# A graph network's last edge sum as a fifth dense product, its bytes read through the transposing DMA

## The diff under test

The gather pass of L2, its end gathers and dst_by_src are removed. Instead the table (now formed in AG, after Hn) is written to memory and read back with two neighbouring nodes per partition (block K of a pair holds the even or the odd nodes), and is split into three bf16 terms. SP then issues transposing DMAs over adj seen as 16-bit pairs: each turns up to 1,792 source rows by 128 pairs (256 bytes a row) into 128 partitions by 1,792 pairs, in three buffers. ScalarE or VectorE casts every other byte of a pair buffer to a bf16 tile. A first pass over the 98 destination blocks forms the sums of the 7 x 128 virtual rows, which are turned and split into terms too; then seven groups of 1,792 sources take 98 such tiles and 7 tiles that VectorE forms as one-hots, which bring each virtual row's sum to its own source. The L3 network runs beside the groups, two of its blocks in each, and each group's final sums follow while the next runs.

```diff
+        UE = LAYERS * NJ // (2 * GT)
+        FIN = [TT[2], REST[1]]
+        Z3S = OHf[:, 0:GT * (3 * AD + 1)]
+        RAWP = [AGB[:, i * QW:(i + 1) * QW].bitcast(U16) for i in range(3)]
+        RINGE = [AGB[:, (3 + i) * QW:(4 + i) * QW].bitcast(BF16) for i in range(NR - 1)]
+        RINGE.append(RING[NR - 1])
+        srel = sb("srel", [P, NV])
+
+        TILE = [(0, K) for K in range(NJ)] + [(g + 1, K) for g in range(NJ // (2 * GT)) for K in range(NJ + NV)]
+        FIRST = {t: n for n, t in enumerate(TILE)}
+        ON_ACT = [K < NJ and n % 8 in (0, 2, 3, 5, 7) for n, (_, K) in enumerate(TILE)]
+        RE = UE * AB
+        A_AT = [NA * (RE // NR + 1) + sum(ON_ACT[:n + 1]) for n in range(len(TILE))]
+        D_AT = [ND * (RE // NR + 1) + n + 1 - sum(ON_ACT[:n + 1]) for n in range(len(TILE))]
+        PAIR = [(g, m) for g in range(NJ // (2 * GT) + 1) for m in range(NJ // 2)]
+        assert RE % NR == 0 and NP % (2 * P) == 0
+
+        def pair_tiles(b):
+            g, m = PAIR[b]
+            return FIRST[g, 2 * m], FIRST[g, 2 * m + 1]
+
+        def v_of(lo, hi, h):
+            return PS[:, 6 * 512:7 * 512].rearrange("p (b h d) -> p h b d", b=4, h=2)[:, h, 0:hi - lo, :]
+
+        def pair_of(n):
+            g, K = TILE[n]
+            return g * (NJ // 2) + K // 2
...
             table_out(1)
-            gather_pass(same_src, order_idx, runs, N4, NIT)
-            for i in range(4):
-                sp.wait_ge(sem(f"runs_out{i}"), 16 * NIT * 3)
-            sp.wait_ge(sem("carry_used"), 1)
-            carry_in(CR[:, :], dbc(runs[H - 1:H, 0:D], P), 0)
-
-            for s in range(NG2):
-                sp.wait_ge(sem("x_ready"), s + 1)
-                sp.dma_start(out[:, s * GW2:(s + 1) * GW2],
-                             X[:, s * GW2:(s + 1) * GW2]).then_inc(sem("out"), 16)
+
+            sp.wait_ge(sem("table_out"), TP + 16)
+            sp.dma_start(AG.rearrange("p (m y) -> p m y", y=2 * D), table.rearrange("(m p e) d -> p m (e d)", p=P, e=2)).then_inc(sem("pair_table"), 16)
+
+            def out_rows(g):
+                sp.wait_ge(sem("x_ready"), g + 1)
+                sp.dma_start(out[:, g * GW2:(g + 1) * GW2], X[:, g * GW2:(g + 1) * GW2]).then_inc(sem("out"), 16)
+
+            sp.wait_ge(sem("table_out"), TP + 16)
+            sp.wait_ge(sem("terms"), UE + NG2)
+            for b, (g, m) in enumerate(PAIR):
+                if b >= 3:
+                    for n in pair_tiles(b - 3):
+                        if ON_ACT[n]:
+                            sp.wait_ge(sem("conv_a"), A_AT[n])
+                        else:
+                            sp.wait_ge(sem("conv_d"), D_AT[n])
+                rows = adj_pairs[NP:NP + NV * P, m * P:(m + 1) * P] if g == 0 else adj_pairs[(g - 1) * 2 * QW:g * 2 * QW, m * P:(m + 1) * P]
+                sp.dma_start_transpose(RAWP[b % 3][:, 0:rows.shape[0]].unsqueeze(1), rows).then_inc(sem(f"ring_in{b % 3}"), 16)
+                if m == NJ // 2 - 1 and g >= 2:
+                    out_rows(g - 2)
+            out_rows(NG2 - 1)
...
-            gather_pass("fwd", N4 - NCH, 16 * NIT, 32, TP + 16)
-            runs_done(3)
-            pool.wait_ge(*dve_at("he_ready"))
-            ends(AG, runs64, endrow[1], 2 * NG)
...
-            gather_pass(N4, NIT, beside=mlp)
+            def turned(g):
+
+                pe.wait_ge(sem("zl_ready"), (LAYERS + 2) * NG2 + g + 2)
+                for b in range(GT):
+                    o = 6 * 512 + b * P
+                    t = pe.transpose(PS[:, o:o + P], ZL[g % 2][:, b * P:(b + 1) * P], ident[:, :])
+                t.then_inc(sem("xl"), 1)
+
+            def made(n):
+                if ON_ACT[n]:
+                    pe.wait_ge(sem("conv_a"), A_AT[n])
+                else:
+                    pe.wait_ge(sem("conv_d"), D_AT[n])
+
+            pe.wait_ge(sem("terms"), UE + NG2)
+            for K in range(NJ):
+                n = FIRST[0, K]
+                made(n)
+                for t in range(3):
+                    for h, c, w in ((0, 0, 512), (1, 512, NV * P - 512)):
+                        m = pe.matmul(PS[h * D:(h + 1) * D, 0:w], TERMS[t][:, K * D:(K + 1) * D], RINGE[n % NR][:, c:c + w],
+                                      start=K == 0 and t == 0, stop=K == NJ - 1 and t == 2, skip_group_check=True)
+                m.then_inc(sem("ring_free"), 1)
+
+            for g in range(NG2):
+                for K in range(NJ + NV):
+                    n = FIRST[g + 1, K]
+                    r = K // NR
+                    if K % NR == 0:
+                        if r == 2 and g:
+                            turned(g - 1)
+                        if r == 2 and g == 0:
+                            pe.wait_ge(sem("zl_ready"), (LAYERS + 2) * NG2 + 1)
+                            for b in range(4):
+                                t = pe.transpose(PS[:, 6 * 512 + b * P:6 * 512 + (b + 1) * P], ZL[0][:, b * P:(b + 1) * P], ident[:, :])
+                            t.then_inc(sem("vt_t"), 1)
+                        for m in range(2):
+                            for i in range(3):
+                                if r == MLP_AT[m] + 2 * i:
+                                    mlp(g * 2 + m, i)
+                    made(n)
+                    stat = (lambda t: TERMS[t][:, K * D:(K + 1) * D]) if K < NJ else (lambda t: VT3[:, t, (K - NJ) * D:(K - NJ + 1) * D])
+                    products(stat, RINGE[n % NR], 2 * ((g + 1) % 2) * 512, 0, K == 0, K == NJ + NV - 1).then_inc(sem("ring_free"), 1)
+            turned(NG2 - 1)
...
-            gather_pass(N4 - NCH, 2 * NIT, beside=mlp)
+            act.wait_ge(sem("pair_table"), 16)
+            for g in range(NG2 + 1):
+                if g < NG2:
+                    act.copy(cols(TERMS[0], g), cols(AG, g)).then_inc(sem("hi"), 1)
+                if g >= 1:
+                    act.wait_ge(sem("rest"), UE + g)
+                    act.copy(cols(TERMS[1], g - 1), REST[(g - 1) % 2]).then_inc(sem("mid"), 1)
+
+            def evacuate(g):
+
+                act.wait_ge(sem("ring_free"), RE + NR + FIRST[g + 1, NJ + NV - 1] + 1)
+                if g >= 2:
+                    act.wait_ge(sem("xl"), NG2 + g - 1)
+                o = 2 * ((g + 1) % 2) * 512
+                act.copy(ZL[g % 2], PS[:, o:o + QW]).then_inc(sem("zl_ready"), 1)
+
+            def virtual_sums():
+
+                act.wait_ge(sem("ring_free"), RE + NR + NJ)
+                act.wait_ge(sem("zl_clear"), 1)
+                act.copy(ZL[0][0:D, 0:4 * P], PS[0:D, 0:4 * P])
+                act.copy(ZL[0][D:P, 0:3 * P], PS[D:P, 0:3 * P]).then_inc(sem("zl_ready"), 1)
+
+            def virtual_split():
+
+                act.wait_ge(sem("vt_t"), 1)
+                for lo, hi, h in ((0, 4, 0), (4, NV, 1)):
+                    t = act.activation(blocks(VT3[:, 0, :])[:, lo:hi, :], v_of(lo, hi, h), ACT.Copy, scale=float(FULL))
+                t.then_inc(sem("vt_hi"), 1)
+                act.wait_ge(sem("vt_rest"), LAYERS + 1)
+                act.copy(VT3[:, 1, :], VR[:, :]).then_inc(sem("vt_mid"), 1)
+
+            for n, (g, K) in enumerate(TILE):
+                if ON_ACT[n]:
+                    b = pair_of(n)
+                    act.wait_ge(sem(f"ring_in{b % 3}"), 16 * (RE // NR + b // 3 + 1))
+                    act.wait_ge(sem("ring_free"), RE + n + 1)
+                    raw = RAWP[b % 3].bitcast(U8).rearrange("p (s e) -> p s e", e=2)
+                    w = NV * P if g == 0 else 2 * QW
+                    act.copy(RINGE[n % NR][:, 0:w], raw[:, 0:w, K % 2]).then_inc(sem("conv_a"), 1)
+                r = K // NR
+                if g and K % NR == NR - 1:
+                    if r == 0:
+                        if g == 1:
+                            virtual_sums()
+                        else:
+                            evacuate(g - 2)
+                    if g == 1 and r == 3:
+                        virtual_split()
+                    for m in range(2):
+                        for i in range(2):
+                            if r == MLP_AT[m] + 2 * i:
+                                mlp((g - 1) * 2 + m, i)
+            evacuate(NG2 - 1)
...
-            project(QE, make_e, lambda g: dve.tensor_scalar(group(T, g), zo, 1.0, None, ALU.mult))
-            dve.sem_inc(sem("t_ready"), 1)
-
             then(dve.tensor_tensor(v3(Hn), bc(vin[:, :], [P, NJ, D]), rowbc(w1row[:, :], NJ), ALU.mult))
             then(dve.scalar_tensor_tensor(Hn[:, :], Hn[:, :], 0.0, AG[:, :], ALU.max, ALU.add))
-
-            dve.sem_inc(sem("dve_at"), 1)
-            dve.wait_ge(sem("table_out"), TP + 16)
-
-
+            project(QE, make_e, lambda g: dve.tensor_scalar(group(AG, g), zo, 1.0, None, ALU.mult))
+            dve.sem_inc(sem("t_ready"), 1)
+            for j in range(2 * GT):
+                t = dve.tensor_scalar(Zf[:, j * P:(j + 1) * P], iota_f[:, :], float(j * P), None, ALU.add)
+            then(t)
+            dve.memset(ZL[0], 0.0).then_inc(sem("zl_clear"), 1)
+            for g in range(NG2 + 1):
```

(185 more changed lines are left out.)

39 lines of the change are left out of this document (12 added, 27 removed).

## The computation

```python
def _L2_gnn_ref(mu, x, edge_index, edge_w, W1, W2, W3, W4):
    h_x = relu(x @ W1.T)
    h_e = relu(edge_w[:, None] @ W2.T)
    h_mu = relu(mu @ W3.T)
    dst, src = edge_index[1], edge_index[0]
    cat_feat = jnp.concatenate([h_x[dst], h_e, h_mu[dst]], axis=1)
    agg = jax.ops.segment_sum(cat_feat, src, num_segments=n_nodes)
    agg = relu(agg @ W4.T)
    return relu(h_x + h_mu + agg)

def _L3_gnn_ref(x, edge_index, edge_attr, u, batch, W1, b1, W2, b2):
    # seg_sum, seg_max, seg_mean of edge_attr over the edges of each src
    h = jnp.concatenate([seg_sum, seg_max, seg_mean, u[batch]], axis=1)
    h = jax.nn.relu(h @ W1 + b1)
    return h @ W2 + b2

h = jnp.maximum(_layernorm(x, axis=-1), 0.0)
x = x + _L1_gnn_ref(h, ...)      # four graph convolutions: sums over src at each dst
h = jnp.maximum(_layernorm(x, axis=-1), 0.0)
x = x + _L2_gnn_ref(h, ...)      # sum over dst at each src
h = jnp.maximum(_layernorm(x, axis=-1), 0.0)
x = x + _L3_gnn_ref(h, ...)
return x
```

## Where the time went without the edit

| | |
|---|---|
| time, median of three runs | 13613.02 us (13596.81 to 13619.77) |
| profiled execution, its own time | 13633.67 us |
| its span in the profile | 13631.9 us |
| TensorE busy | 7716.9 us (57%) |
| VectorE busy | 5791.5 us (42%) |
| ScalarE busy | 5139.3 us (38%) |
| GpSimd busy | 7525.4 us (55%) |
| granted TensorE clock, mean | 0.685 |

### Its profile

One profiled execution on the slowest core, in us unless ns is written; L12 is line 12 of the kernel. 1 busy time (PEld: TensorE's weight loads), 2 busy tenths in 40 slices (PEclk: granted clock), 3 DMA queues, 4 the chain that ended last, 5 costly groups with the idle time before them and its releaser, 6 DMA issues.

```text
span 13631.9 us, 225841 instructions
## 1 busy us (share of the span) xinstructions
PE 7716.9 (57%) x60690; PEld 5494.1 (40%) x60690; DVE 5791.5 (42%) x10211; ACT 5139.3 (38%) x8214; POOL 7525.4 (55%) x7181
## 2 busy tenths in 40 slices
PE   2333333357887745545530499999999994421111
PEld 2222222246766633434420255565665653211110
DVE  5555555546666634455420233434444443211112
ACT  0111111035555523412210388888888881100000
POOL 5888888777777775777777500000000004777777
PEclk6555555567777765656665799999999995555555
DMA  4444444323333379825630367676766762333332
GB/s 135 142 138 139 141 140 135 124 72 91 91 91 90 92 65 193 212 66 138 138 78 0 99 204 206 188 205 188 206 206 188 206 188 45 66 66 66 66 66 56
DMA packets 2566524, 1712.19 MB, mean 126 GB/s; under 512 B 1443526, under 2 KB 2379052, under 8 KB 2566020
## 3 DMA queue, kind: packets, MB, share of 16 engines
q1 hardware_dynamic: 2183220, 1216.73, 35.4%
q0 software_dynamic: 229568, 212.09, 7.3%
q10 hardware_dynamic: 153360, 277.67, 5.5%
HBM read 1148.08 MB, written 557.48 MB: 125 GB/s over the span
## 4 chain that ended last, share of the span: by engine, by line
POOL 48%; PE 26%; issue 19%; DMA 2%; DVE 2%; SPq 1%; ACT 1%; POOLq 1%; ACTq 0%; DVEq 0%
POOL G L626 25%; PE PS L1061 23%; POOL adj L692 12%; POOL records L656 9%; POOL AG L674 1%; SPq L494 1%; POOL EA L713 1%; DMA records<-RT,IDX 0%; PE PS L942 0%; DMA AG<-runs,endrow_src 0%; DMA AG<-adj 0%; PE PS L764 0%; POOLq L692 0%; DMA dinv_n<-dinv 0%; ACT RT L1286 0%
## 5 line engine op out<-in xcount | busy, mean ns | idle before, releaser
L626 POOL DMA_INDIRECT G<-node_table,IDX x3328 | 3644.3, 1095 | 2121.4 <-issue 1104.5
L1411 ACT CAST AG<-AG 128x1792 bf16<-128x1792 uint8 x1176 | 1970.2, 1683 | 776.9 <-DMA AG<-adj 673.3
L1952 DVE CAST AG<-AG 128x1792 bf16<-128x1792 uint8 x1176 | 1286.4, 1094 | 1996.5 <-PE PS L1061 1629.5
L1061 PE MATMUL PS<-AG,T 128*64 128x512 bf16 (+1 forms) x17696 | 2050.3, 354 | 90.6 <-ACT AG L1411 62.5
L692 POOL DMA_INDIRECT adj<-OH,EA x1664 | 1722.5, 1035 | 652.1 <-issue 556.2
L656 POOL DMA_INDIRECT records<-RT,IDX x1664 | 1628.8, 979 | 530.4 <-issue 495.8
L721 POOL DMA_INDIRECT AG<-node_table,srow x28 | 32.0, 1142 | 2602.6 <-issue 2602.6
L1061 PEld LDWEIGHTS PS<-AG,T 128*64 128x64 bf16 x17696 | 997.9, 110 | 771.0 <-ACT AG L1411 67.3
L1597 DVE TENSOR_TENSOR_SCAN S<-M,S,PS 128x512 f32<-128x512 bf16 x414 | 528.4, 1276 | 1715.1 <-PE PS L738 1711.5
L1061 PE MATMUL PS<-AG,RT 128*64 128x512 bf16 (+1 forms) x8848 | 1208.2, 353 | 0.0
L1150 ACT COPY R<-PS 128x512 f32<-128x512 f32 x416 | 243.9, 586 | 2523.2 <-PE PS L747 2523.2
(11 more groups left out here) (332 smaller groups left out, 14042.8 us busy)
## 6 DMA issues: line engine op xcount, KB each, us to landing
AG<-adj SPq DMA_DIRECT2D x2940, 224.0 KB, 2.8
adj<-Z ACTq DMA_DIRECT2D x105, 1568.0 KB
G<-records SPq DMA_DIRECT2D x624, 128.0 KB
M<-same_dst SPq DMA_DIRECT2D x416, 128.0 KB
fill_rows<-Z ACTq DMA_DIRECT2D x104, 512.0 KB, 2.6
G<-node_table,IDX POOLq DMA_INDIRECT x3328
runs_l<-R SPq DMA_DIRECT2D x208, 256.0 KB
G<-fill_rows SPq DMA_DIRECT2D x208, 256.0 KB
```

Of the source, the lines that this page charges most:

```text
L626: pool.indirect_dma_start(G[:, i, q * D:(q + 1) * D], None, table, bass.IndirectOffsetOnAxis(ap=IDX[:, i, q:q + 1], axis=0)).then_inc(sem( ...
L1061: m = pe.matmul(PS[h * D:(h + 1) * D, base + c:base + c + w], stat(t), rhs[:, h * QW + c:h * QW + c + w], start=start and t == 0, stop=Fal ...
L1411: act.copy(RING[i], RAW[i]).then_inc(sem("conv_a"), 1)
L1952: dve.tensor_copy(RING[i], RAW[i]).then_inc(sem("conv_d"), 1)
```

## On the chip

Change in run time: -8.4%.

The changed kernel takes 12475.49 us (median of eight runs, 12452.02 to 12492.3) against 13617.62 us beside it: ratio 0.9162, 95% interval 0.9152 to 0.9172, so 1,142 us less. The profiled execution took 12462.3 us, with a span of 12460.5 us.

The account below looks back on a forecast made before the run. The transposing feed was to pace the new pass slightly more than TensorE: 1,035 us, 1,150 if transposing is dearer, 1,230 with start and tail instead of 2,252, giving 12,610 us, 8 times in 10 between 12,420 and 13,350.

Parts of the forecast that it names:

- TensorE's terms: New dense pass: seven groups of 105 tiles about 845 us, half-width pass about 80, edge network's fp32 products some 80.
- The casts: New pass, per group: ScalarE 103 us, VectorE 40 or some 70 if byte pairs read slower; both fit into 120 us.
- The feed's term: New pass: about 660,000 transposed 256 B rows at 25 ns, 1,035 us on 16 engines, pacing slightly more than TensorE.
- the stretch of 115 us: New pass: if transposing is a little dearer, it takes 1,150 us, where the feed was put at 1,035.
- The start: Ahead of the new pass: three-term table split, round trip through memory and vector work moved ahead add about 70 us.
- The strongest way to the other side: New pass's feed: a transposed row above 55 ns makes the feed 2,270 us and the kernel 13,730, slower than before.
- The prediction's direction: Whole kernel: faster than before, chance 0.83; the same 0.02, slower 0.15.
- start and tail: Around the new pass: with them its 1,150 us become a stage of 1,230 us instead of 2,252.

## Afterwards

### Why the prediction was right, and which term was mis-sized

**The main cause.** The kernel is 1,142 us faster because the stretch that GpSimd set is gone. Before, its indirect gathers and the end gathers filled the 2,252 us behind L2's table, and GpSimd was busy for 1,676 of them. The chain of work that ended last in the kernel before, from 11230 us to its end, lies 64% in the gathers of that pass and 24% in issue, time in which the engine waited for nothing that the profile shows; nothing hid them:

```profile
by line: POOL G L626 63.6%; issue 23.6%; POOL AG L674 3.2%; PE PS L764 1.9%; DMA AG<-runs,endrow_src 1.1%; PE PS L758 0.9%; SPq L428 0.6%; ACT G L1157 0.5%; PE PS L807 0.5%; PE PS L814 0.3%; POOLq L623 0.3%; DVE Hn L1514 0.3%; DVE Hn L1520 
```

The dense pass in their place uses GpSimd for 0. From the table's write to the end the kernel before took 2,251 us (11381.3 to 13631.9) and the changed one 1,093 (11367.7 to 12460.5), with 15 us more of vector work ahead of that write: 1,143 us less, which is the whole of the measured 1,142. The four convolutions are as they were, 3,366 us of TensorE in 3,480 against 3,381. What lies ahead of the new pass differs by up to 40 us between the profiled executions of the changed kernel and its variants (the first transfer of the pass starts between 11404.6 and 11444.0 us), so stages are compared here and not points in time.

**What paces the new pass.** The forecast had the transposing feed pacing slightly more than TensorE, 1,035 us against 845 + 80 + 80. The runs show two limits of almost the same length, counted from the first transfer to the end. With one bf16 term in place of three, a third of TensorE's work, the pass took 1,010 us (kernel 12,423); with the same rows brought by plain transfers it took 1,016 us, TensorE busy 99% (kernel 12,425); as changed it takes 1,046. Taking one limit away wins only 30 to 36 us, as the other stands right behind it. What the forecast lacked is that the feed is interrupted: the seven one-hots in a row at each group's end need no transfer, and meanwhile the casts and the feed stop. An estimate from the changed kernel's rows: a group's 1,792 x 49 rows at 22.9 ns on 16 engines take 126 us of the feed, and around the one-hots it ran for 8 us at a share of 0.35 and for 8 at 0.58, which loses 8.6 us more, 134 in all; TensorE's work is 132 us a group (922 over seven), and a group took 135 (947 over seven). By it, spreading the one-hots can win some 25 us at most. Spread one by one over the group, they no longer stopped the feed, and the profiled pass was 19 us shorter and the median 14 (12,478 against 12,492 us), with intervals that overlap: the stop and its end are seen in the traces, what it costs is known only roughly.

**TensorE's terms** were right: seven groups of 105 tiles were put at 845 us, the L3 network's products at 80 and the first half-width pass at 80. In the trace the rate of the four convolutions holds (a tile every 1.146 us, 842 us for 735), the L3 products show 64 us, and the first pass took 90 with its first transfer. The granted clock was 1.00 in the groups.

**The casts** were right, with room to spare: ScalarE's 1,683 ns is unchanged, and VectorE reads every other byte at the 1,094 ns of a dense cast, where 70 us a group had been allowed instead of 40. The seven one-hots of a group, 1,152 ns each, were not in VectorE's sum; its 435 us in the groups' 947 had room for them.

**The feed's term was mis-sized; the mechanism was right.** A straight line through the mean packets of two queues gave 25 ns for a 256 B row, 1,035 us in all, and the pass was then stretched to 1,150 us in case turning is dearer. Measured with the feed at full rate (one-hots left out, kernel 12,398 us, DMA share 1.00, 179 GB/s) a turned row costs 22.9 ns, 942 us in all, and at the lower shares of the other runs 21.8 to 22.6; a plain one costs 20.6 to 20.8. So turning is dearer, by 5 to 11%, but the line had more than room for it, and the stretch of 115 us was not needed. The pass took 1,037 us to its last product, 113 less than the 1,150. Of the other 22 us between 12,610 and 12,475, the start gives 8 and the rest is that the forecast was counted from the profiled execution, some 14 us above the median. That 1,037 is so near the unstretched 1,035 is luck: a row costs less than the line said, the line was drawn on below both of its points, and the first pass, the stops and the tail make up for it. The section "X-Bar Transpose (TRN2)" of the Trainium skill's page "Advanced Engine Details and Errata" has transposing transfers as fast as regular ones, at 350 to 400 GB/s, some 90% of a plain copy. The runs bear out the ratio and not the rate: these 256 B rows came at 179 GB/s turned, and plain ones would reach 199 at a share of 1.00 (an estimate, 175 over 0.88). So turning alone doesn't keep the rate down; that the short row does is likely, but no run here varied its length.

**The start** was put at 70 us. Moving two of VectorE's operations ahead and the table's way out to memory, back and into three terms took about 62: 15 more before the table leaves (118 us from the end of the row normalisation, against 103), and 46.5 from the table's write to the first transfer.

**The strongest way to the other side**, a turned row above 55 ns, is ruled out by the 22.9 ns. The prediction's direction needed only that a row stay below some 53 ns, 2.3 times what it costs (the 2,252 us less 80 of start and tail, over 658,560 rows on 16 engines).

### What to carry to other kernels

A stage paced by GpSimd's indirect transfers can be worth a dense product that does far more arithmetic: 658,560 rows turned by DMA and 735 tiles of products cost half of 1,664 gathers with their scans. Price the feed by packets, not by bytes: a line through packet sizes that the trace already shows came within a tenth, here with some luck. Where feed and TensorE are equally long, look for what stops one of them at a boundary (here seven tiles in a row that need no transfer) before making either of them faster.

### What the runs showed of the hardware

- Turning shows more in the issue than in the transfer: an issue on SyncE takes 1,668 ns at the median (from 1,150 to 3,876), against 368 for the plain one of the same rows, and the DMA engines take 21.8 to 22.9 against 20.6 to 20.8 ns a row.
- Casting every other byte costs neither engine more than casting them all: 1,683 ns on ScalarE and 1,094 on VectorE for 128 x 1,792.
- The profile's HBM count leaves the turned bytes out. The page of the changed kernel, and then that of the run with plain transfers:

```profile
HBM read 1065.41 MB, written 502.11 MB: 126 GB/s over the span
```

```profile
HBM read 1234.00 MB, written 502.11 MB: 140 GB/s over the span
```

The difference, 168.59 MB, is 658,560 rows of 256 B. The DMA queues of the two pages count them in both (1305.01 and 1304.98 MB on the first queue).
